# A fused convolution and attention kernel: gated loads, pieces laid out two quadrants apart, both adds of image 0 on the vector engine, and image 0's second norm ahead of image 1's first

## The edit

- SyncE no longer issues all loads at once: X of image 0 waits for image 0's first norm, w1 and X of image 1 for the fifth tap of image 0's convolution, the weights of attention A for the fifth tap of image 1's, those of attention B for the first kv.
- The pieces are laid out by exclusive-or instead of by rotation: pieces 0 and 1 (and 2 and 3) stand two quadrants apart, so that one transpose covers 64 partitions; each of two places has two transposes instead of four.
- X of image 0, second half, is added on DVE, not on POOL.
- DVE finishes sums, statistics and norm of image 0 ("conv1", 0) and its attention input first, and takes image 1's statistics and norm ("conv0", 1) in between and after it; ACT and POOL follow the same order.
- The PSUM banks that stand outside the usual ones go to the third tile, not the second; the waits follow. Eight filler matmuls instead of five run after the first 1x1 convolution.

```diff
-EVENTS = [("conv0", 0), ("conv0", 1), ("conv1", 0), ("conv1", 1), (A, 0), (A, 1)]
+EVENTS = [("conv0", 0), ("conv1", 0), ("conv0", 1), ("conv1", 1), (A, 0), (A, 1)]
+def quadrant(g, q):
+    return g ^ (q // 2 | q % 2 << 1)
...
-        kv_pair = [pairs[3 if t.t == 1 else 0] for t in TILES]
-        q_bank = [OT if t.t == 1 else QB for t in TILES]
+        kv_pair = [pairs[3 if t.t == 2 else 0] for t in TILES]
+        q_bank = [W if t.t == 2 else QB for t in TILES]
...
             load_pieces(1)
+            sp.wait_ge(x_norm_ready, 1)
             load_x(0)
+            sp.wait_ge(taps_done, 1)
             sp.dma_start(w1_sb[:], w1).then_inc(w1_loaded, 16)
             sp.dma_start(b1_sb[:], b1).then_inc(w1_loaded, 16)
             load_x(1)
+            sp.wait_ge(taps_done, 2)
             sp.dma_start(wq_sb[:, A], wq[:, A]).then_inc(attn_loaded[A], 16)
...
+            sp.wait_ge(kv_done, 1)
             sp.dma_start(wq_sb[:, Bs], wq[:, Bs]).then_inc(attn_loaded[Bs], 16)
...
-                            r = (g + q) % GH
+                            r = quadrant(g, q)
...
+                    if tap == 4:
+                        last.then_inc(taps_done, 1)
...
             pe.wait_ge(ts_done[1], B)
-            keep_clock(5)
+            keep_clock(8)
             def bank_free(t, *done):
-                if t.t == 1:
+                if t.t == 2:
                     pe.wait_ge(l1_sum, B * 4)
                 elif t.t:
                     for d in done:
-                        pe.wait_ge(d, 1 if t.t == 2 else t.t)
+                        pe.wait_ge(d, 2 if t.t == 3 else t.t)
...
             def attend(t):
                 if t.t:
                     pe.wait_ge(o_done, t.t)
-                else:
-                    for d in (*rot_done, vt_done):
-                        pe.wait_ge(d, 2)
...
             def linear(t):
                 if t.t:
                     pe.wait_ge(w_done, t.t)
+                else:
+                    pe.wait_ge(rot_done[Q], 3)
...
 (ScalarE)
-            for b in range(B):
-                pointwise_input(b)
+            pointwise_input(0)
...
             attention_input(A, 0)
+            pointwise_input(1)
...
 (VectorE, x_fold; the same pairs in x_gn_end)
-                for r in range(GH):
-                    here, there = (slice(i * SQ, (i + 1) * SQ) for i in (r, (r + 1) % GH))
+                for here, there in swapped:
                     last = dve.transpose(x_folded[here, b, 1, 1:3], x_stats[there, b, 1])
...
             for m in range(CH):
                 trade(0, m)
-            add_traded(0, 0)
-            conv0_stats(0, 0)
-            conv0_stats(0, 1)
+            for m in range(CH):
+                add_traded(0, m)
+            for m in range(CH):
+                conv0_stats(0, m)
             gn(EV["conv0", 0])
...
-            for q in range(2):
+            for q in range(4):
                 pointwise_sum(0, q)
                 pointwise_stats(0, q)
+            gn_fold(EV["conv1", 0])
             conv0_stats(1, 0)
-            for q in range(2, 4):
-                pointwise_sum(0, q)
-                pointwise_stats(0, q)
+            gn_end(EV["conv1", 0])
+            attention_input(A, 0)
             conv0_stats(1, 1)
             gn_fold(EV["conv0", 1])
-            gn_fold(EV["conv1", 0])
             gn_end(EV["conv0", 1])
-            gn_end(EV["conv1", 0])
-            attention_input(A, 0)
...
 (GpSimd)
-            add_traded(0, 1)
             gn(EV["conv0", 0])
...
-            for e in (EV["conv0", 1], EV["conv1", 0]):
+            for e in (EV["conv1", 0], EV["conv0", 1]):
                 gn(e)
```

More of the change, by code:

```diff
@@ L141, in build @@
         x_norm_ready, x_normed_act, x_normed_dve = sem("x_norm_ready"), sem("x_normed_act"), sem("x_normed_dve")
-        conv_done = sem("conv_done")
+        conv_done, taps_done = sem("conv_done"), sem("taps_done")
         ts_done = [sem(f"ts_done{m}") for m in range(CH)]
@@ L328, in _ @@
                 if t.t == 0:
-                    keep_clock(2, W)
+                    keep_clock(2, OT)
                 if t.t == LAST:
@@ L339, in _ @@
                 if t.t == 0:
-                    keep_clock(3, W)
+                    keep_clock(3, CT)
                 elif t.t >= LAST - 1:
@@ L477, in half_stats @@
                 dve.bn_stats(bn6[:, e, m, c, :], X[:, b, m, c * BANK:(c + 1) * BANK]).then_inc(bn_done[e], 1)
+            low, high = slice(0, P // 2), slice(P // 2, P)
+            swapped = ((low, high), (high, low))
             def x_fold(b):
@@ L505, in x_gn_end @@
                 dve.transpose(x_norm[:, b, 0], x_group_norm[:, b].unsqueeze(3).to_broadcast([P, 2, TB, 8]))
-                for r in range(GH):
-                    here, there = (slice(i * SQ, (i + 1) * SQ) for i in (r, (r + 1) % GH))
-                    last = dve.transpose(x_norm[there, b, 1], x_group_norm[here, b].unsqueeze(3).to_broadcast([SQ, 2, TB, 8]))
+                for here, there in swapped:
+                    last = dve.transpose(x_norm[there, b, 1], x_group_norm[here, b].unsqueeze(3).to_broadcast([P // 2, 2, TB, 8]))
                 last.then_inc(x_norm_ready, 1)
@@ L521, in trade @@
                 if b:
-                    dve.wait_ge((res_done, res_pool)[m], 1)
+                    dve.wait_ge(res_done, m + 1)
                 dve.wait_ge(conv_done, b + 1)
@@ L533, in conv0_stats @@
             def conv0_stats(b, m):
-                if b or m:
-                    dve.wait_ge(res_pool, b * CH + m)
+                if b:
+                    dve.wait_ge(res_pool, m + 1)
                 else:
-                    dve.wait_ge(res_done, 1)
+                    dve.wait_ge(res_done, m + 1)
                 for c in range(2):
@@ L845, in turned @@
     def turned(parts):
-        return np.stack([np.concatenate([parts[q][(r - q) % GH] for r in range(GH)]) for q in range(PIECES)], axis=1)
+        return np.stack([np.concatenate([parts[q][quadrant(r, q)] for r in range(GH)]) for q in range(PIECES)], axis=1)
     w0 = np.asarray(L0_conv_W).reshape(CH, GH, CG, CG, TAPS).transpose(0, 1, 3, 4, 2)
```

## What the kernel has to compute

```python
x = x + conv3x3_grouped(_gn(x))        # 8 groups; output (group, channel, pixel) re-read as (pixel, channel)
x = x + conv1x1(_gn(x))                # 256 x 256, with bias
x = x + linear_attention_A(_gn(x))     # 16 heads of 16, rope, softmax, context per token
x = x + linear_attention_B(_gn(x))

def _gn(v, G=32, eps=1e-05):
    g = v.reshape(B_, G, C_ // G, H_, W_)
    m = jnp.mean(g, axis=(2, 3, 4), keepdims=True)
    s = jnp.var(g, axis=(2, 3, 4), keepdims=True)
    return ((g - m) / jnp.sqrt(s + eps)).reshape(v.shape)
```

## The kernel as it stood

| | |
|---|---|
| time, median of 2 runs | 285.55 us (282.59 to 288.51) |
| profiled execution, its time | 281.36 us |
| its span, slowest core | 279.6 us (cores 276.9 to 279.6) |
| PE busy | 220.1 us (79%) |
| DVE busy | 216.9 us (78%) |
| POOL busy | 148.4 us (53%) |
| ACT busy | 139.9 us (50%) |
| granted TensorE clock, by core | 0.939 to 0.957 |

### Profiler output for the unedited kernel

How to read it: one execution, slowest core, us unless ns; L and a number is a source line. 1 busy time by engine, 2 the same in 40 slices (tenths; PEclk the granted TensorE clock), 3 DMA queues, 4 the chain that set the end, 5 groups by cost and what they waited for, 6 DMA issues and landing times.

```text
span 279.6 us, 7377 instructions; the slowest of 8 cores (276.9 to 279.6 us)
## 1 busy us (share of the span) xinstructions
PE 220.1 (79%) x3148; PEld 135.8 (49%) x3148; DVE 216.9 (78%) x463; ACT 139.9 (50%) x207; POOL 148.4 (53%) x138
## 2 busy tenths in 40 slices
PE   0968998906979878689889619989864699999875
PEld 0424763402536554547647316756633565765553
DVE  2695465970899979688988995998989589998842
ACT  1022002062320849849458295649547837856950
POOL 8101146020617364667867553777857367886831
PEclk9979997995999999999999977999998699999999
DMA  7999000000000000000000000000001010110112
GB/s 160 301 341 306 28 5 0 0 0 0 0 0 0 5 0 4 1 6 0 2 2 2 0 0 4 0 5 0 2 2 38 4 38 4 40 40 2 38 40 77
DMA packets 5248, 10.45 MB, mean 37 GB/s; under 512 B 736, under 2 KB 2784, under 8 KB 5216
## 3 DMA queue, kind: packets, MB, share of 16 engines
q1 hardware_dynamic: 5216, 9.98, 11.4%
HBM read 7.88 MB, written 2.10 MB: 36 GB/s over the span
## 4 chain that ended last, share of the span: by engine, by line
PE 29%; ACT 26%; DVE 24%; issue 10%; POOL 6%; DMA 3%; SPq 0%; ACTq 0%; DVEq 0%; POOLq 0%
ACT C L408 9%; PE pair L269 8%; ACT V L398 8%; PE pair L259 5%; PE pair L283 5%; ACT E L388 5%; PE pair L216 5%; DVE KT L624 4%; ACT XN L359 4%; DMA XR<-xr 3%; DVE total L609 2%; DVE bn L477 2%; POOL RA L772 2%; PE pair L309 2%; PE pair L227 2%
## 5 line engine op out<-in xcount | busy, mean ns | idle before, releaser
L269 PE MATMUL pair<-wq_sb,XN 128*128 128x512 f32 x128 | 60.7, 618 | 10.4 <-ACT XN L359 8.8
L408 ACT ACTIVATE C<-pair 32x512 f32<-32x512 f32 x64 | 40.6, 634 | 55.6 <-PE pair L283 55.1
L772 POOL TENSOR_TENSOR RA<-RA,RB 128x512 f32<-128x512 f32 x32 | 40.5, 1274 | 24.1 <-DVE RB L597 24.0
L398 ACT ACTIVATE V<-VT 32x512 f32<-32x512 f32 x64 | 40.2, 628 | 10.4 <-DVE VT L616 9.3
L777 POOL TENSOR_TENSOR RA<-RA,peak 128x512 f32<-128x512 f32 x32 | 33.9, 1061 | 17.3 <-DVE peak L605 17.3
L269 PEld LDWEIGHTS pair<-wq_sb,XN 128*128 128x128 f32 x128 | 23.7, 195 | 37.3 <-issue 36.0
L359 ACT ACTIVATE XN<-X,norm 128x1024 f32<-128x1024 f32 x12 | 22.3, 1910 | 29.7 <-DVE norm L470 29.6
L309 PE MATMUL pair<-o_sb,wl_sb 128*128 128x256 f32 x128 | 31.9, 392 | 3.2 <-ACT lin_sb L420 3.2
L609 DVE TENSOR_REDUCE total<-E 128x32 f32<-128x512 f32 x32 | 21.8, 681 | 11.1 <-ACT E L388 11.1
L283 PE MATMUL pair<-V,KT 128*32 128x64 f32 x1024 | 18.6, 223 | 14.6 <-DVE KT L624 14.4
L283 PEld LDWEIGHTS pair<-V,KT 128*32 128x32 f32 x1024 | 16.4, 109 | 26.4 <-issue 26.4
(11 more groups left out here) (62 smaller groups left out, 322.3 us busy)
## 6 DMA issues: line engine op xcount, KB each, us to landing
XR<-xr SPq DMA_DIRECT2D x8, 306.0 KB, 8.4
X<-x SPq DMA_DIRECT2D x4, 512.0 KB, 12.8
y<-lin_sb SPq DMA_DIRECT2D x7, 256.0 KB, 2.5
wq_sb<-wq SPq DMA_DIRECT2D x2, 768.0 KB, 13.9
w_sb<-w SPq DMA_DIRECT2D x1, 640.0 KB, 8.9
wl_sb<-wl SPq DMA_DIRECT2D x2, 256.0 KB, 14.2
w_sb<-w SPq DMA_DIRECT2D x1, 256.0 KB, 10.8
rope_sb<-rope SPq DMA_DIRECT2D x1, 256.0 KB, 14.5
```

Source lines behind the costliest of these rows:

```text
L269: last = pe.matmul(kv_pair[t.t][:, u * BANK:(u + 1) * BANK], XN[t.batch][:, k, t.j * C + u * P:t.j * C + (u + 1) * P], wq_sb[:, t.layer, k ...
L398: last = act.activation(V4[rows, tb], VT[t.t % 2][rows], ACT.Copy)
L408: last = act.activation(C4[rows, cg].rearrange("p a e b -> p a b e"), CT[rows, :].rearrange("p (s b e) -> p b s e", s=S, b=TB), ACT.Copy, ...
L772: pool.tensor_tensor(ra, ra, RB[w][t.t % 2][:], ALU.add).then_inc(add_done[w], 1)
```

## A guess before measuring

It took a chain of dependent steps, not a full engine, to bound the first 91 us. Terms 1.3 + 3.9 + 1.7 + 0.7 = 7.6 us, off 281.4 to 282.6 us, gave about 273.8 us, 8 in 10 between 268.5 and 279.0.

## Measured

Faster: a run takes 3.7% less time than it did.

The changed kernel takes 275.75 us (median of 11 runs, 271.38 to 283.67), the kernel before 288.07 us in the same comparison (median of 10, 282.01 to 294.08). The ratio is 0.9627, with a 95% interval of 0.9585 to 0.9669. Its profiled execution took 272.81 us; the spans of its cores are 267.0 to 271.0 us. In some executions of either kernel TensorE's clock was granted at about 0.86 on some or all cores and the time was some per cent longer: the ratio leaves these out, while the two medians hold them, and on the chip of the first four experiments most executions were of this kind, so those are read by their stretches up to the attention.

What follows compares the result with a forecast made beforehand.

Steps and rivals of the forecast that it cites:

- The order of the norms: Between image 0's last sums and the first kv: doing image 0 first lets ACT start near 56.8, not 60.67; 3.9 us gained.
- The transposes: Before image 0's convolution: two transposes instead of four in each of two sets shorten the path by about 1.0 us.
- The adds of image 0: After image 0's convolution: the DVE add replaces one of 3.28 us on POOL but delays the first statistics; counted as even.
- Holding back the loads: At the start, before image 0's convolution: holding back the later loads may give the pieces 0.3 us.
- The clock of the first convolution: Image 0's convolution: perhaps 1 us more if it finds the clock up after a shorter pause; outside the sum.
- The first kv at full clock: First attention tile: PE idles about 2 us instead of 8.8, so kv takes 3.67 us rather than 5.33; 1.7 us gained.
- The second kv: Second kv no longer waits for image 1's sums (1.5 us), of which DVE's order lets perhaps 0.7 us through.
- the front: Stretch before image 0's convolution: 1.0 us from transposes and 0.3 us from held-back loads, 1.3 us in the sum.
- The rival forecast: Attention weights land late, DVE stalls before the 1x1 convolution's first sum, matmul order slower: 290 us; slower by over 2%: 0.03.

Runs made afterwards that it cites:

- the first four experiments: Changed kernel without load waits: 279.98 us; kernel before with only those waits: 285.68; kernel before with only the new norm order: 284.17; changed kernel with old layout: 279.32.

## Looking back

### Why the prediction was right on the time, with three terms missed

The forecast was 273.8 us, 7.6 us less than 281.4 (a ratio of 0.973), from four terms: 1.3 us ahead of the first convolution, 3.9 us from the order of the norms, 1.7 us from a first kv (the key and value matmuls of the first attention tile) at full clock, 0.7 us from a second kv that waits for less. The measured ratio of 0.9627 is a little over 10 us, and the profiled slowest cores differ by 8.6 us (279.6 to 271.0). Two causes make most of it: image 0's norm for the attention no longer stands behind image 1's (3.9 us), and the loads no longer starve TensorE of instructions in image 0's convolution (2.0 to 3.4 us by core). The next are 1.0 us for the transposes and, on three of the eight cores, 1.5 us for a convolution that begins at the high clock.

- **The order of the norms: right, mechanism and size.** Forecast 3.9 us. With this order put alone into the kernel before, the start of the 1x1 convolution to the last sum fell from 8.61 to 8.11 us, the last sum to the first kv from 11.84 to 8.45, and the kernel by 3.8 us (287.97 to 284.17). Two of the three statistics in one row of the chain, image 1's norm and its normalizing on ACT were each on the path only because the programs had them first.

- **The transposes: right.** Forecast 1.0 us; the convolution starts 0.96 us earlier (medians of the cores), and with the old layout put back 1.1 us later.

- **The adds of image 0: right.** Forecast even. DVE's two adds take 2.32 us and POOL's single one took 3.28, but all four statistics now come behind the adds: from the first transpose of the result to the 1x1 convolution 11.51 us before, 11.46 after.

- **Holding back the loads: the step that failed.** The forecast gave it 0.3 us, for pieces that land earlier. They didn't land earlier: the chain of the slowest core has 7.33 us for the first pieces, before it was 7.07. The gain lay elsewhere. With all loads at the start, image 0's convolution took 13.9 us and had a gap of 1.07 to 2.44 us on every core; with the waits it took 10.85 us without a gap. With only the waits put into the kernel before it fell to 10.85 us too, on the five cores where the clock was up, and with the waits taken out of the changed kernel it took 14.5. The gap sits at a fixed count of instructions, after 207 recorded matmuls, and 56 short instructions more ahead of it move it to 179. A further gap, where there is one, comes 128 matmuls later or a multiple of it; with the weight loads 128 matmuls are 256 instructions. So TensorE waits there for its next block of instructions. That block travels on the same DMA engines as the loads. On core 0 the DMA view of 22 to 23 us before, and of 19 to 20 us after, shows it:

```profile
q1 hardware_dynamic: 59, 0.27, 84.5%
q8 instruction: 1, 0.02, 6.1%
```
```profile
q1 hardware_dynamic: 48, 0.14, 39.9%
q8 instruction: 1, 0.02, 6.0%
```

  (queue: packets, MB, share of the DMA engines). On core 0 the packet of instructions starts at 22.97 us beside loads that fill the engines, and at 19.83 us when they are held back; the next ones at 27.87 and 24.02. On the eight cores it starts 6.3 to 8.3 us after the convolution's first matmul before, and 3.1 to 4.3 us after it in the changed kernel; and at every gap, in both kernels and in the variants, TensorE goes on 1.0 to 1.6 us after the end of such a packet. The times add up. Matmul 79 begins the block before the one that is missing at 207. The packet starts 3.8 to 4.4 us after that matmul in the kernel before and 0.7 to 1.9 us after it in the changed one, it takes 0.9 to 1.8 us, and the 128 matmuls in between last 4.2 us at the high clock: 4.2 + 1.0 + 1.4 = 6.6 us is 2.4 us too late, 0.8 + 1.0 + 1.4 = 3.2 us is in time. Measured, the matmul behind the gap comes 8.6 to 9.9 us after the first one on the five cores of the kernel before with a high clock, and 6.5 us after it in the changed kernel: 2.0 to 3.4 us, 1.0 us more than the idle time of the timeline. On the three cores with a low clock it comes after 10.1 to 10.6 us, and after 8.0 where the kernel before has only the waits added. Whether the packet is asked for late or waits in a queue behind the loads is not shown.

  The pages count 25 such packets with 0.41 MB in q8, about 16 KB each. The Trainium skill, "Runtime: NRT & Kernel Launch", section "Instruction fetch mechanics", says that an engine's instruction memory is a FIFO, refilled in blocks of 16 KiB, or 256 instructions, over a DMA queue of its own, and that the cost of crossing a block is "mostly hidden". The size of the packets and the distance of the gaps agree with it. The hiding does not hold under the load traffic of this kernel, where a block cost 2.0 to 3.4 us. The chain of waits of the slowest core before had the sign already, 1.11 us put down to "issue" in the middle of a row of equal matmuls:

```profile
17.01 8.99 PE pair L216 x200
25.99 1.11 issue
27.11 4.34 PE pair L216 x114
```

- **The clock of the first convolution: left out of the sum.** The forecast named it beside the sum, as "perhaps 1 us" if a shorter pause finds the clock up. In the kernel before, three cores (the slowest among them) had paused for 2.63 to 2.91 us and the clock was low from the start of the convolution or fell soon after it: 207 matmuls in 8.99 to 9.08 us instead of 7.48. In the changed kernel the pause was at most 1.8 us and all eight began at the high clock. So on these three cores the convolution gained 1.5 us more. The waits on the loads don't give this: with them alone three cores still took 12.35 us instead of 10.85.

- **The first kv at full clock: too large.** Forecast 1.7 us on the slowest core. The pause ahead of kv fell from 8.8 us to 2.4 as expected, but after 2.4 us the clock fell on four of the eight cores (5.37 us for kv) and stayed up on the other four (3.67). The time is that of the slowest core, and there kv took 5.37 us, so the time profits little. With 13 fillers instead of 8 (matmuls that only keep the clock up) kv was at the high clock on all cores, but started 1.7 us later; the ratio, 0.9668, can't be told from 0.9627.

- **The second kv: nothing.** Forecast 0.7 us. It does start 11.0 us earlier (80.61 to 69.58), but its reader, DVE, is busy with image 1's sums and norms without a break, and its rotation moves from 85.00 to 75.68, by 9.3 us like the first kv. From the first kv to the first context matmul the slowest core takes 25.95 us before and 25.94 after. From the first context matmul to the end both kernels take 188.8 us (188.87 and 188.81): the attention keeps its pace, as forecast, and hands the gain of the front on.

So the forecast was near in part by luck: a front too small by 2.7 us (1.3 us forecast, 4.0 measured) and a clock and second kv too large, by 1 us on the median core and 2.4 us on the slowest, partly cancel. The range held the time, and the front's mechanism was missed.

The rival forecast, that the attention weights come too late, did not come: they are asked for at 33.59 us and DVE's first sum starts at 41.86, without waiting for them in the slowest core. On one core (4) DVE waits 0.36 us for the last of these loads, and its kv starts no later than on the others (54.61 us). Nor was the new layout's matmul order slower: with the old one put back the convolution took 10.84 us, with the new one 10.85.

Open: in the changed kernel four cores still show gaps of 0.35 to 2.65 us in image 1's convolution, while other loads run or shortly after, at the counts of 335, 463 and 591 matmuls, all whole blocks behind 207. They reach the path: on the slowest core the chain holds two of them, and its 1x1 convolution starts 12.24 us after the first transpose instead of 11.46.

```profile
31.57 0.82 issue
...
36.88 0.35 issue
```

Whether loads placed elsewhere would remove them wasn't tried. Nor was it tried which of the four waits is worth what.

### What to carry to other kernels

Loads that aren't needed yet are not free, even where nothing waits for their data: here a fast row of small matmuls used up a block of 256 instructions in 4.2 us and needed the DMA engines for the next. Look for idle time put down to "issue" inside a row of equal instructions, at the same count on every core, and try holding back the loads that run beside it. And where two independent items share in-order engines, put the one whose successor starves first on every engine; here that was worth 3.9 us with no work removed.

### What the runs showed of the hardware

- TensorE stood still at block borders while loads ran at about 320 GB/s, 256 instructions (128 matmuls and their weight loads) apart and at the same count on all cores: first after 207 recorded matmuls (1.07 to 2.45 us idle), or after 179 with 56 instructions more ahead (1.01 to 1.84 us), then 128 matmuls later on most cores (0.2 to 3.4 us). With the loads held back, the first of these gaps is gone on all cores. TensorE goes on 1.0 to 1.6 us after the end of the packet of instructions.
- The clock after a pause between matmuls isn't settled by the length of the pause. At the start of the first convolution it stayed up after all pauses of up to 1.84 us, and was low or fell within 3 us after all of 2.63 us and more; in between both occur: it fell after 1.95 us and stayed up after 2.11 and 2.16 in the kernel before with only the new order of the norms, stayed up after 2.13 in the changed kernel without the waits on the loads and with 20 short fillers, and fell after 2.20 and 2.26 with the old layout. Within the convolution it stayed up after a gap of 2.44 us in the kernel before (core 2) and fell after 2.45 without the waits on the loads (core 3). Ahead of kv, after 2.4 us, it fell on four cores and stayed up on four. A convolution that begins at the low clock takes 1.5 us more (12.35 against 10.85 us), and kv 1.7 us more (5.37 against 3.67).
- The 32x32 matmuls run equally fast in both layouts of rows: 10.84 and 10.85 us for one image.
